# Third attention: the multiplication by the reciprocal row sums on GpSimd instead of VectorE

## The diff under test

VectorE keeps only the reciprocal. GpSimd multiplies the probabilities, one step after another, and the splits of the query and key weights, which GpSimd made one after another as the weights arrived, are now put between these multiplications: each stands ahead of the multiplication of the step after the one in which TensorE projects with that weight.

```diff
@@
+        inverse_2 = sem("inverse_2")
@@
+        SPLIT2_AT = {}
+        for step, e in EVENT2.items():
+            kind, b, i, bank = PJ2[e]
+            if (kind, i) in SPLIT2 and b == 0:
+                SPLIT2_AT.setdefault(step + 1, []).append((kind, i))
@@
-            for kind, i in SPLIT2:
+            def split2_weight(kind, i):
                 n, (high, low) = (0, wq2) if kind == "q" else (1, wk2)
                 pool.wait_ge(wq_in if kind == "q" else wk_in, 16 * (i + 1))
                 own(pool.tensor_copy(high[:, :, :], wqkv23[:, n]))
                 pool.tensor_tensor(low[:, :, :], wqkv23[:, n], plain(high[:, :, :]), ALU.subtract).then_inc(parts_2, 1)
+
+            def normalise2(u):
+                c = u % 4
+                pool.wait_ge(inverse_2, u + 1)
+                p = Pr[c][:, 0:(u % TPB + 1) * P]
+                pool.tensor_scalar(p, p, erec[:, c:c + 1], None, ALU.mult).then_inc(ca["p_ready"], 1)
+
+            for n in range(STEPS2):
+                for kind, i in SPLIT2_AT.get(n, ()):
+                    split2_weight(kind, i)
+                normalise2(n)
@@
                 def inverse(u):
                     c = u % 4
                     dve.wait_ge(ca["e_ready"], u + 1)
-                    own(dve.reciprocal(erec[:, c:c + 1], esum[:, c:c + 1]))
-                    p = Pr[c][:, 0:(u % TPB + 1) * P]
-                    ts(p, p, erec[:, c:c + 1], None, ALU.mult).then_inc(ca["p_ready"], 1)
+                    dve.reciprocal(erec[:, c:c + 1], esum[:, c:c + 1]).then_inc(inverse_2, 1)
```

## The computation

```python
def _L2_attn_ref(x, w_aq, w_ak, w_av, w_ao):
    q = jnp.einsum('bim,ghmd->bghid', x, w_aq)
    k = jnp.einsum('bim,gmd->bgid', x, w_ak)
    v = jnp.einsum('bim,gmd->bgid', x, w_av)
    q = _rope(q)
    k = _rope(k)
    qk_mult = jnp.asarray(D_HEAD ** (-0.25), dtype=x.dtype)
    s = jnp.einsum('bghid,bgjd->bghij', q * qk_mult, k * qk_mult)
    ...
    s = s - jnp.asarray(INF_APPROX, dtype=s.dtype) * mask
    p = jax.nn.softmax(s, axis=-1)
    o = jnp.einsum('bghij,bgjd->bghid', p, v)
    r = jnp.einsum('bghid,ghdm->bim', o, w_ao)
    return r
```

## Where the time went without the edit

| what | value |
|---|---|
| time, median of 3 runs | 1249.67 us (1249.21 to 1251.7) |
| span of the profiled execution | 1247.1 us |
| PE busy | 1157.1 us (93%) |
| DVE busy | 732.1 us (59%) |
| ACT busy | 591.5 us (47%) |
| POOL busy | 209.1 us (17%) |
| L2303, DVE multiplication by the reciprocal, x128 | 56.4 us, mean 441 ns |
| L2286, DVE row maxima of the last two attentions, x256 | 126.8 us, mean 496 ns |

### Its profile

How to read it: one execution, slowest core, us unless ns; L and a number is a source line. 1 busy time by engine, 2 the same in 40 slices (tenths; PEclk the granted TensorE clock), 3 DMA queues, 4 the chain that set the end, 5 groups by cost and what they waited for, 6 DMA issues and landing times.

```text
span 1247.1 us, 18476 instructions
## 1 busy us (share of the span) xinstructions
PE 1157.1 (93%) x6276; PEld 788.9 (63%) x6276; DVE 732.1 (59%) x2037; ACT 591.5 (47%) x1465; POOL 209.1 (17%) x262
## 2 busy tenths in 40 slices
PE   5989988988999978999999999999999999999999
PEld 4644444523267555666667668877777777776887
DVE  3878726846244378889898853335444444446574
ACT  2735562677822223555555542415555555555140
POOL 3240023521500421010100012010212021110000
PEclk9979999999999998999999999999999999999999
DMA  9001100050222400000000020220000000000001
GB/s 262 5 3 48 49 30 1 18 172 1 101 76 74 169 0 18 14 13 13 13 5 10 9 85 9 80 85 9 26 18 18 17 26 18 18 9 2 0 1 34
DMA packets 26896, 48.66 MB, mean 39 GB/s; under 512 B 3774, under 2 KB 20126, under 8 KB 25734
## 3 DMA queue, kind: packets, MB, share of 16 engines
q1 hardware_dynamic: 24070, 38.13, 9.5%
q0 software_dynamic: 2736, 9.37, 2.6%
HBM read 40.36 MB, written 9.19 MB: 40 GB/s over the span
## 4 chain that ended last, share of the span: by engine, by line
PE 73%; DVE 16%; ACT 6%; issue 4%; POOL 1%; DMA 1%; SPq 0%; ACTq 0%; DVEq 0%; POOLq 0%
PE bank L1144 9%; PE bank L1135 8%; PE bank L1328 8%; PE bank L1139 5%; PE bank L1373 4%; PE bank L1242 4%; PE bank L1323 4%; PE bank L1203 3%; PE bank L1481 2%; PE bank L1037 2%; PE bank L1048 2%; PE bank L1532 2%; PE bank L1499 2%; DVE R L2319 2%; PE bank L957 1%
## 5 line engine op out<-in xcount | busy, mean ns | idle before, releaser
L2286 DVE CUSTOM_DVE_ANT_0 bank<-bank,mask_row 128x128 f32<-128x128 f32 (+3 forms) x256 | 126.8, 496 | 148.4 <-PE bank L1135 147.9
L1575 ACT COPY R<-bank 128x512 f32<-128x512 f32 (+5 forms) x175 | 94.9, 555 | 217.3 <-PE bank L1144 123.5
L1729 ACT ACTIVATE R<-bank,nm 128x128 f32<-128x128 f32 (+3 forms) x256 | 136.3, 532 | 116.4 <-DVE nm L2286 115.2
L1135 PE MATMUL bank<-R 128*128 128x512 f32 (+3 forms) x384 | 135.3, 437 | 0.0
L1139 PE MATMUL bank<-identf,R 128*128 128x128 f32 x640 | 113.0, 276 | 8.4 <-DVE R L2303 8.2
L1575 ACT COPY PT<-bank 128x128 f32<-128x128 f32 (+3 forms) x256 | 108.5, 425 | 24.5 <-PE bank L1139 24.5
L1139 PEld LDWEIGHTS bank<-identf,R 128*128 128x128 f32 x640 | 79.8, 142 | 39.8 <-DVE R L2303 22.3
L1144 PE MATMUL bank<-PT,R 128*128 128x512 f32 (+3 forms) x256 | 74.7, 435 | 5.6 <-ACT PT L1575 5.6
L1144 PEld LDWEIGHTS bank<-PT,R 128*128 128x128 f32 x256 | 47.5, 189 | 34.9 <-issue 15.4
L2188 DVE TENSOR_REDUCE W<-bank 128x1 f32<-128x128 f32 (+3 forms) x128 | 57.0, 485 | 17.8 <-PE bank L913 16.9
L1135 PEld LDWEIGHTS bank<-R 128*128 128x128 f32 x384 | 58.9, 193 | 1.7 <-DVE R L2319 1.1
(11 more groups left out here) (374 smaller groups left out, 2553.0 us busy)
## 6 DMA issues: line engine op xcount, KB each, us to landing
W<-in_wq SPq DMA_DIRECT2D x32, 128.0 KB, 2.0
W<-in_wo SPq DMA_DIRECT2D x2, 2048.0 KB, 8.2
W<-in_egu SPq DMA_DIRECT2D x1, 2816.0 KB
W<-in_wk SPq DMA_DIRECT2D x20, 128.0 KB, 2.0
R<-xg SPq DMA_DIRECT2D x5, 512.0 KB, 4.5
yg<-R SPq DMA_DIRECT2D x5, 512.0 KB, 3.1
W<-in_wa SPq DMA_DIRECT2D x2, 1024.0 KB, 5.7
W<-in_wb SPq DMA_DIRECT2D x2, 1024.0 KB, 6.9
```

The costliest lines, as they stand in the source:

```text
L1135: return mm(PS[u % 4][:, 0:n], q[:, t * P:n], k[:, 0:n], start=True, stop=True)
L1575: return nc.scalar.copy(dst, src)
L1729: return fn(Pr[c][:, 0:n], PS[c][:, 0:n], ACT.Exp, scale=-1.0, bias=nm[:, c:c + 1], accum_out=esum[:, c:c + 1])
L2286: return dve.tensor_tensor_reduce(out=s[:, 0:n], in0=s[:, 0:n], in1=mask_row[:, SEQ - n:SEQ], scale=-1.0, scalar=-MASKED, op0=ALU.add, op1 ...
```

## On the chip

New time over old: 1.012, so slower.

| | before | after |
|---|---|---|
| time, median | 1249.44 us (1247.31 to 1251.7, 4 runs) | 1263.15 us (1262.87 to 1267.4, 4 runs) |
| ratio | | 1.012, 95% interval 1.0098 to 1.0143 |
| span of the profiled execution | 1247.1 us | 1261.0 us |
| granted TensorE clock, mean | 0.986 | 0.982 |

The change made the kernel 13.7 us slower. TensorE's granted clock was 1.00 (2.4 GHz) from 500 to 720 us in both profiles, so the clock does not explain the loss there.

The account below looks back on a forecast made before the run. The loop's order between VectorE and a nearly full TensorE was taken as the bound. Terms of +4 (product), -4.5 (splits), -4 (two-rotation units) and about -1 us summed to about -5 us: 1245 us, range 1236 to 1259.

Parts of the forecast that it names:

- the loop sets the pace: Third attention: order between VectorE and TensorE sets the loop; reciprocal still precedes the 384-column multiplication that TensorE needs after a rotation.
- The ceiling of about 20 us: Third attention: TensorE's short waits on VectorE allow at most about 20 us gain, though 56 us leave VectorE.
- The product's price: 384-column multiplication on GpSimd after each rotation: 0.53 us, with reciprocal and handover 0.12 us more, about +4 us over 36 rotations.
- The hand-over: Passing from VectorE's reciprocal to GpSimd's multiplication after a rotation: about 0.05 us, within the 0.73 us estimated there.
- No more collisions of split and product: Weight splits and products, in order on GpSimd, cannot overlap: 15 query splits at some 0.3 us, -4.5 us.
- Relief of VectorE in units (a head of a batch row) with two rotations: In six units, two products of about 0.42 us no longer stand between the rotations: -0.7 us each, -4 us.
- Earlier maxima and exponentials: Would take about 1 us from the waits of TensorE's products by the values (line 1144).
- The rival named in the prediction: GpSimd multiplies at two-input rate, 384 columns over 1 us, rotation waits +0.6 us, splits late: about 1268 us; slower 0.30.

## Looking back

### Why the prediction was wrong

The prediction was about 5 us faster; the kernel became 13.7 us slower (ratio 1.012, 1.0098 to 1.0143). The main cause: GpSimd's multiplication takes 1.24 us for 384 and 1.56 us for 512 columns, and the two stand one behind the other between a rotation on VectorE and TensorE's transposition of the 512 columns. The loop from one rotation to the next runs 36 times; 16 of these turns, which took 7.41 to 8.04 us before, now take about 8.75 us, and all 36 together 15.7 us more. With only the 384- and 512-column products put back on VectorE the kernel took 1244.86 us, 0.2% below the 1247.77 us of the kernel before beside it.

- **That the loop sets the pace, not VectorE's load: right, for most turns.** The prediction said that an order is kept: rotation, reciprocal, product, transposition. The chain of waits goes this way before and after the change, with the same rotation (2.82 us) and projection (1.40 us) in it. In six turns in which TensorE also projects values it had been busy throughout; they grew by 0.2 us only, from 8.57 to 8.77 us.

- **The ceiling of about 20 us: too high.** The prediction added the waits of the weight loads (17.5 us) to those of the matmuls (4.5 us). The weight loads run beside the matmuls, and from 500 to 720 us the profile has the matmuls busy for 208.4 of 220 us: 11.6 us idle for all reasons.

- **The product's price: the step that failed.** The prediction took 0.53 us for 384 columns on GpSimd, from a copy (616 ns for 512 columns) and a cast (449 ns for 256 in the mean). It measured 1.243 us, 0.71 us more. A copy's rate was carried over to another operation: the product by one factor per partition runs at 2.5 ns a column, and with a constant factor at the same 2.5 ns. The Trainium skill, in "GPSIMD Engine Reference", section 4.1 Engine selection, says that one-input operations on this engine run roughly at line rate and two-input ones about half as fast as VectorE's. Here the copy fits the first half as far as a row goes (616 ns for 512 columns), and the one-input product does not: it took 1563 ns for 512 columns where the two-input product took 1040 ns and VectorE's own product, with no split beside it, 489 ns. The measurement decides. The hand-over, put at 0.05 us without a row, was 0.08 us in the chain (568.25 to 568.34), where VectorE's own step from reciprocal to product took 0.02 us; this is no part of the failure.

- **The second product: left out of the sum.** The prediction added the delay of the 384-column product alone. On one engine in order the 512-column product begins only when that one is done; the pair took 2.79 us in the chain, where before the change TensorE transposed and computed scores between the two. How the time hangs on the pair is shown by three lengths. With products of 128 columns only (1.2 us for two) the kernel took 1244.8 us, 0.2% below the kernel before; with the two-input product (1.87 us) 1247.5 us, not to be told from before; with the change as made (2.81 us) 13.7 us more than before. A turn with one rotation took 7.56, 7.78 and 8.75 us. From the first to the second length it grew by 0.22 us, as much as the first product alone (605 to 826 ns): the second, 1.04 us, still ended within the 1.20 us of transpositions and scores that the first one releases. At 1.56 us it no longer did, and the turn grew by 0.97 us for 0.94 us more of product.

- **No more collisions of split and product, -4.5 us: right in kind, too large.** With the splits in their new places and the products left on VectorE the kernel gained 0.22% (0.11 to 0.33%), about 2.8 us, and VectorE's 512-column product fell from 584 to 489 ns in the mean, the 384-column one from 526 to 427 ns. The prediction's 0.3 us a split came from no row. The Trainium skill, in "SBUF — State Buffer", section Who interferes with whom, says that VectorE's `tensor_scalar` in its two-port mode and GpSimd block each other on a shared port pair. The trace agrees as far as it goes: a 512-column product that ran beside a split took 1.02 us, where it took 489 ns in the run that moved only the splits.

- **Relief of VectorE in units (a head of a batch row) with two rotations, -4 us: seen where it was forecast, and lost again behind it.** Between the two rotations of a unit the turn fell from 4.68 us to 3.94 to 4.26 us after the change, 3.6 us in seven turns (the prediction counted six). The turn behind it grew by 1.2 us, from 7.54 to 8.75 us. With the splits in their new places and products of only 128 columns on GpSimd, the first fell by 0.74 us and the second grew by 0.41 us, so some 0.3 us a unit was left; the turns of units with one rotation grew by 0.14 us each, and the kernel's time (1244.8 us) was no lower than with all products on VectorE and the same places (1244.92 us).

- **Earlier maxima and exponentials, -1 us: not shown.** The weight loads' wait for the transposed probabilities fell from 8.4 to 5.0 us from 500 to 720 us, but TensorE also came to them later, and no run takes the two apart.

- **The rival named in the prediction came close, in part by luck.** It said: if the product runs at the rate of the 945 ns that a two-input operation took for 256 columns, the loop grows by 0.6 us a rotation and the time is about 1268 us. The product took 923 ns for 256 columns, the 36 turns grew by 0.44 us in the mean, and the time was 1263.15 us. But it did not run at a two-input rate: the 945 ns are the mean of weight splits that took 725 to 1064 ns each, placed between the products they took 726 ns in the mean, and the same product as a two-input operation took 613 ns. The other half of that sentence, splits that come late for the projections, did not happen: no projection waited for a split in the trace.

What stays open: why this operation takes 2.5 ns a column on GpSimd. The constant factor rules out the reading of the factors from memory, and no run went further.

### What to carry to other kernels

Price a moved instruction by the same operation on the engine that takes it over; a copy or a cast of the same size is no stand-in, and if the trace has no such row, give the slow case as much weight as the fast one. When a product in a loop moves to an engine that runs in order, add up the products that stand there one behind the other: the first delays the loop, and each further one does so by what the work between them does not cover. A change of two parts is worth taking apart: the placement of the splits alone was a gain of 2.8 us that the slow products, some 16.5 us dearer than VectorE's, hid.

### What the runs showed of the hardware

On GpSimd a multiplication of fp32 by one factor per partition took 283 ns and 2.5 ns a column (603 ns for 128 columns, 1563 for 512), and by a constant about 73 ns less. The same product as a two-input operation with the factor broadcast along the columns was faster, 399 to 1040 ns, or (1040 - 399) / 384 = 1.67 ns a column, and the engine's copies and casts were faster still (616 ns for a copy of 512 columns). On this engine one input more was not slower but a third quicker at 512 columns, 1040 against 1563 ns.
